# Edge counting with two source halves packed into one number, and ScalarE sharing the source rows

### Which function is being tuned?

```python
x = x + _L0_gnn_ref(_layernorm(x, axis=-1), edge_index, ...)   # two attention layers over the edges
x = x + _L0_ffn_ref(_layernorm(x, axis=-1)[None], ...)[0]
# inside the graph layer, twice:
e = leaky_relu(a_src[src] + a_dst[dst])
ex = exp(e - segment_max(e, dst)[dst])
alpha = ex / (segment_sum(ex, dst)[dst] + EPS)
out = segment_sum(alpha[:, :, None] * h[src], dst)
```

### What was edited?

The columns of sources are halved. A source in the upper half (from 625) has 625 subtracted, and its one-hot row holds 6144 in place of 1, so that one PSUM number of 625 columns carries both halves' counts. A constant product sets the accumulator to an offset first. A group of 36 columns is counted into two PSUM banks, two groups by turns; then ScalarE splits off the upper count by rounding (`round_off`), and VectorE adds both counts to the tile's row of 1,250 in SBUF (`unpack`), from which the logarithm is taken. VectorE makes the destination one-hots, six columns in one compare with the column innermost, and 25 of each 36 source rows; ScalarE makes the other 11 in two passes each. Before the counting, VectorE works out halves and weights of all edges and clears three rows; the arithmetic of the tiles' bounds is adapted to groups of 36 columns.

```diff
-CHUNKS_COUNTED = ((1024, N - 1024), (0, 512), (512, 512))
+GROUP = 36
+EDGES = GROUP * P
+RADIX = 6144.0
+LEVEL = (1229.0, 90.0)
+ROUND = 1.5 * 2.0 ** 23
+HALF_PADDED = 628
+CHUNKS_HALF = ((0, 512), (512, HALF - 512))
-    XS, XT, RING, PAIR = 4, 3, 3, 2
-    GROUP = PAIR * BLOCK
-    EBP = EB + 1
-    ETP = EBP * BLOCK
+    XS, XT, RING, PIECE = 4, 3, 3, 6
+    PIECES = GROUP // PIECE
+    ETP = ET + GROUP
+    MOST = NT * -(-ET // GROUP)
+    ON_ACT = (2, 2, 2, 2, 2, 1)
+    assert len(ON_ACT) == PIECES and PIECES % RING == 0
...
+    one_dst = mem("one_dst", [P, RING, P, PIECE], F16)
+    apart = mem("apart", [P, 2, HALF_PADDED], F16)
+    spread = mem("spread", [P, P, PIECE], F16)
+    from_tile = mem("from_tile", [P, GROUP], F16)
+    level = mem("level", [P, BANK], F16)
+    minus_level = mem("minus_level", [P, P], F16)
...
-        def counts(j):
-            at = 3 * (j % 2)
-            return banks[:, at:at + 3, :].rearrange("p b n -> p (b n)")
+        def counts(g):
+            return banks[:, ds(2 * (g % 2), 2), :].rearrange("p b n -> p (b n)")[:, 0:HALF]
...
+        def place(b, i):
+            return ((b + 1) % RING) * PIECE + i
+        def ring(b):
+            return (b + 1) % RING
...
+                eng.tensor_scalar(upper[:, :], src[:, 0:ET], float(HALF), None, ALU.is_ge).then_inc(casts, 1)
+                eng.wait_ge(casts, 5)
+                eng.tensor_scalar(worth[:, 0:ET], upper[:, :], RADIX - 1.0, 1.0, ALU.mult, ALU.add)\
+                   .then_inc(casts, 1)
+                eng.scalar_tensor_tensor(src[:, 0:ET], upper[:, :], -float(HALF), src[:, 0:ET],
+                                         ALU.mult, ALU.add).then_inc(casts, 1)
+                eng.wait_ge(casts, 7)
+                eng.tensor_scalar(minus_src[:, :], src[:, :], -1.0, None, ALU.mult).then_inc(minus_ready, 1)
+                eng.tensor_scalar(minus_worth[:, :], worth[:, :], -1.0, None, ALU.mult).then_inc(minus_ready, 1)
...
+            def rows_of(j, g, at, b):
+                eng.wait_ge(free, PIECES * g + b + 1)
+                eng.tensor_tensor(one_dst[:, ring(b), :, :], spread[:, :, :],
+                                  from_tile[:, b * PIECE:(b + 1) * PIECE].unsqueeze(1)
+                                  .to_broadcast([P, P, PIECE]), ALU.is_equal).then_inc(dst_ready, 1)
+                for i in range(PIECE - ON_ACT[b]):
+                    col = at + (b * PIECE + i)
+                    eng.tensor_scalar(one_src[:, place(b, i), 0:HALF], const["iota"][:, 0:HALF],
+                                      src[:, ds(col, 1)], worth[:, ds(col, 1)], ALU.is_equal, ALU.mult)\
+                       .then_inc(src_ready, 1)
+            def unpack(g, tile):
+                lower, upper_half = number[:, ds(tile, 1), 0:HALF], number[:, ds(tile, 1), HALF:N]
+                eng.wait_ge(above_ready, g + 2)
+                eng.scalar_tensor_tensor(rest[:, :], above[:, :], -RADIX, counts(g + 2), ALU.mult, ALU.add)\
+                   .then_inc(bank_read, 1)
+                eng.scalar_tensor_tensor(upper_half, above[:, :].unsqueeze(1), float(EDGES // 2), upper_half,
+                                         ALU.add, ALU.add).then_inc(number_ready, 1)
+                eng.wait_ge(bank_read, g + 3)
+                eng.scalar_tensor_tensor(lower, rest[:, :].unsqueeze(1), float(EDGES // 2), lower,
+                                         ALU.add, ALU.add).then_inc(number_ready, 1)
             def finish(j):
                 eng.wait_ge(ln_ready, j + 1)
-                eng.scalar_tensor_tensor(ln_c[:, j, :], lns[:, :], NONE_TIMES, lns[:, :],
+                eng.scalar_tensor_tensor(ln_c[:, j, 0:N], lns[:, :], NONE_TIMES, lns[:, :],
                                          ALU.mult, ALU.min).then_inc(out_ready, 1)
+            def clear(tile):
+                eng.memset(number[:, tile, :], 0.0).then_inc(cleared, 1)
...
+            for tile in range(3):
+                clear(tile)
+            eng.wait_ge(cleared, 3)
+            eng.memset(number[:, 0, 0:1], 0.0).then_inc(number_ready, 2)
+            eng.wait_ge(casts, 7)
+            eng.wait_ge(levels, 3)
+            eng.memset(from_tile[:, 0:1], 0.0).then_inc(dst_ready, 1)
             for j, first, last, shift in spans(eng, True):
...
+                with eng.Fori(first, last) as g:
+                    at = first_column(g, shift)
+                    eng.wait_ge(dst_ready, PIECES * g + 1)
+                    eng.tensor_scalar(from_tile[:, :], dst[:, ds(at, GROUP)], -float(j * P), None, ALU.add)\
+                       .then_inc(from_ready, 1)
+                    eng.wait_ge(from_ready, g + 1)
+                    for b in range(PIECES):
+                        if b == PIECES // 2:
+                            eng.wait_ge(cleared, 3 + max(j - 2, 0))
+                            unpack(g - 1, tile_of(j, g, first))
+                        rows_of(j, g, at, b)
                 if j == 0:
                     weigh(NT - 1)
                     logits()
+                    eng.memset(ln_c[:, :, N:NP], -MASK).then_inc(ln_pads, 1)
                 if 1 <= j <= KC:
                     second_weights(j - 1)
                 if j == KC + 1:
                     eng.wait_ge(v2_hi, 1)
                     eng.scalar_tensor_tensor(v2[1][:, :, :], v2f[:, :, :], S_TURN, v2[0][:, :, :],
                                              ALU.mult, ALU.subtract).then_inc(v2_lo, 1)
-                if j >= 1:
-                    finish(j - 1)
+                if 2 <= j:
+                    finish(j - 2)
+                if 2 <= j < NT - 1:
+                    clear((j - 2) % 3)
+            unpack(last - 1, (NT - 1) % 3)
+            finish(NT - 2)
             finish(NT - 1)
...
+            def round_off(g):
+                eng.wait_ge(count_done, g + 2)
+                eng.activation(rounded[:, :], counts(g + 2), ACT.Copy, bias=ROUND, scale=1.0 / RADIX)\
+                   .then_inc(rounded_ready, 1)
+                eng.wait_ge(rounded_ready, g + 2)
+                eng.wait_ge(number_ready, 2 * g + 4)
+                eng.activation(above[:, :], rounded[:, :], ACT.Copy, bias=-ROUND).then_inc(above_ready, 1)
+            def log(j, g):
+                eng.wait_ge(number_ready, 2 * g + 4)
                 if j >= 1:
                     eng.wait_ge(out_ready, j)
-                eng.activation(lns[:, :], counts(j)[:, 0:NP], ACT.Ln, bias=const["none"][:, 0:1], scale=2.0)\
+                eng.activation(lns[:, :], number[:, j % 3, :], ACT.Ln, bias=const["none"][:, 0:1], scale=2.0)\
                    .then_inc(ln_ready, 1)
...
-            eng.wait_ge(minus_ready, 1)
-
+            eng.wait_ge(minus_ready, 2)
+            eng.activation(apart[:, 0, 0:1], const["one"][:, 0:1], ACT.Copy).then_inc(act_ready, 2)
             for j, first, last, shift in spans(eng, True):
...
+                with eng.Fori(first, last) as g:
+                    at = first_column(g, shift)
+                    for b in range(PIECES):
+                        if b == PIECES // 2:
+                            round_off(g - 1)
+                        eng.wait_ge(free, PIECES * g + b + 1)
+                        for i in range(PIECE - ON_ACT[b], PIECE):
+                            k = sum(ON_ACT[0:b]) + i - (PIECE - ON_ACT[b])
+                            col = at + (b * PIECE + i)
+                            eng.wait_ge(act_ready, sum(ON_ACT) * g + (k + 1 if k else 2))
+                            eng.activation(apart[:, k % 2, 0:HALF], const["iota"][:, 0:HALF],
+                                           ACT.Abs, bias=minus_src[:, ds(col, 1)]).then_inc(apart_ready, 1)
+                            eng.wait_ge(apart_ready, sum(ON_ACT) * g + k + 1)
+                            eng.activation(one_src[:, place(b, i), 0:HALF], apart[:, k % 2, 0:HALF],
+                                           ACT.Relu, bias=worth[:, ds(col, 1)],
+                                           scale=minus_worth[:, ds(col, 1)]).then_inc(act_ready, 1)
                 if j == 0:
                     read_h(NT - 1)
                 if j == KC + 1:
...
                     eng.wait_ge(a_turn, 1)
                     eng.activation(a_turned[:, :], a_out[0:HEADS * NT, 0:P], ACT.Copy).then_inc(a_kept, 1)
                 if j >= 1:
-                    log(j - 1)
-            log(NT - 1)
+                    log(j - 1, first)
+            round_off(last - 1)
+            log(NT - 1, last)
...
+            eng.wait_ge(weighted_ready, NT - 1)
+            eng.wait_ge(h_read, NT - 1)
+            eng.wait_ge(levels, 3)
+            eng.wait_ge(bounds_ready, 2)
+            def open_counts(g, stop):
+                for a, n in CHUNKS_HALF:
+                    mm = eng.matmul(counts(g)[:, a:a + n], minus_level[:, :], level[:, 0:n],
+                                    start=True, stop=stop, skip_group_check=True)
+                return mm
```

(145 more changed lines are left out.)

### Where does the old version spend its time?

How to read it: one execution, slowest core, us unless ns; L and a number is a source line. 1 busy time by engine, 2 the same in 40 slices (tenths; PEclk the granted TensorE clock), 3 DMA queues, 4 the chain that set the end, 5 groups by cost and what they waited for, 6 DMA issues and landing times. The chain is left out here.

```text
span 1842.3 us, 29924 instructions
## 1 busy us (share of the span) xinstructions
PE 1709.9 (93%) x9906; PEld 998.0 (54%) x9906; DVE 1112.9 (60%) x1768; ACT 838.4 (46%) x1299; POOL 266.2 (14%) x116
## 2 busy tenths in 40 slices
PE   6898898699999989999998999999999969998999
PEld 3444444366655646555553555665556536665555
DVE  7989888589999846433321455555555556665301
ACT  2267777688888737311111333333333325655200
POOL 1000000378888514000000000000000000000000
PEclk9999999899999989999999999999999989999999
DMA  4001000011222240121100211112121225440111
GB/s 167 18 26 46 18 17 9 0 29 36 48 33 35 20 148 1 52 78 40 38 26 26 68 68 67 67 67 67 67 67 67 67 87 185 148 146 30 57 64 49
DMA packets 49731, 108.41 MB, mean 59 GB/s; under 512 B 16638, under 2 KB 18776, under 8 KB 49532
## 3 DMA queue, kind: packets, MB, share of 16 engines
q1 hardware_dynamic: 49596, 107.38, 19.1%
q10 hardware_dynamic: 64, 0.08, 0.0%
HBM read 79.02 MB, written 28.43 MB: 58 GB/s over the span
## 5 line engine op out<-in xcount | busy, mean ns | idle before, releaser
L874 POOL TENSOR_TENSOR base<-s_row,ln_c 128x1250 f32<-128x1250 f32 x80 | 227.7, 2849 | 54.1 <-DVE top L929 53.3
L773 PE MATMUL fs<-one_src,one_dst 128*128 x1062 | 204.7, 341 | 19.4 <-DVE one_src L625 14.0
L93 PE MATMUL di_l<-x2t_hi,ph_hi 128*128 128x512 f16 (+1 forms) x576 | 196.6, 341 | 5.2 <-POOL p L1491 3.8
L94 PE MATMUL di_l<-x2t_lo,ph_hi 128*128 128x512 f16 (+1 forms) x576 | 196.6, 341 | 0.0
L95 PE MATMUL di_l<-x2t_hi,ph_lo 128*128 128x512 f16 (+1 forms) x576 | 196.6, 341 | 0.0
L998 PE MATMUL at_o<-pt,h 128*128 128x384 f32 (+1 forms) x480 | 185.9, 525 | 0.0
L625 DVE TENSOR_SCALAR one_src<-iota,src 128x1250 f16 x354 | 166.3, 544 | 20.8 <-PE fs L773 15.0
L773 PEld LDWEIGHTS fs<-one_src,one_dst 128*128 x1062 | 101.5, 96 | 121.4 <-issue 97.3
L93 PE MATMUL co_c<-ps_hi,hid_hi 128*128 128x305 f16 (+1 forms) x384 | 115.0, 299 | 20.3 <-DVE ps_lo L1793 19.7
L985 PE MATMUL at_t<-ident,q 128*128 128x128 f32 x800 | 107.3, 283 | 28.5 <-ACT q L908 27.8
L1550 DVE SCALAR_TENSOR_TENSOR pt_lo<-di_t,pt_hi 128x1280 f16<-128x1280 f32 x32 | 47.7, 1492 | 140.5 <-ACT pt_hi L1504 140.5
(11 more groups left out here) (254 smaller groups left out, 3252.9 us busy)
## 6 DMA issues: line engine op xcount, KB each, us to landing
logits_t<-lg SPq DMA_DIRECT2D x32, 625.0 KB, 3.6
logits_in<-logits_t SPq DMA_DIRECT2D x32, 625.0 KB, 4.6
phf<-in_phi SPq DMA_DIRECT2D x32, 384.0 KB, 3.9
w2f<-in_w2t SPq DMA_DIRECT2D x16, 384.0 KB, 3.9
s_row<-a_rows SPq DMA_DIRECT2D x9, 640.0 KB, 5.6
ew1f<-in_fw SPq DMA_DIRECT2D x6, 768.0 KB, 5.2
wf<-in_fw SPq DMA_DIRECT2D x12, 384.0 KB, 5.0
xs<-in_x SPq DMA_DIRECT2D x10, 384.0 KB, 4.5
```

The source lines that it names most:

```text
L93: eng.matmul(out, lh, rh, start=first, stop=False, skip_group_check=True)
L94: eng.matmul(out, lh, rl, start=False, stop=False, skip_group_check=True)
L773: mm = eng.matmul(counts(j)[:, a:a + n], one_dst[:, ds(slot(pair, m) + i, 1), :], one_src[:, ds(slot(pair, m) + i, 1), a:a + n], start=Fal ...
L874: eng.tensor_tensor(base[:, k % 2, 0:N], s_row[:, head % 2, 0:N], ln_c[:, j, 0:N], ALU.add)\
```

### What were the times without the change?

| | us |
|---|---|
| median of three runs | 1846.33 |
| lowest and highest run | 1840.74 and 1846.54 |
| profiled execution, its own time | 1844.12 |
| span of its profile | 1842.3 |
| TensorE busy in the span | 1709.9 (93%) |
| VectorE busy | 1112.9 (60%) |
| ScalarE busy | 838.4 (46%) |
| first count matmul starts, last one starts | 111.5 and 345.0 |

### What was predicted before the run?

ScalarE was to bound the counting at about 22 us a tile: ten tiles about 220 us from 108 us, plus about 7, end near 335 instead of 348.3; less 2 us preparation, some 12 us gained: 1834 us, range 1811 to 1858.

### Faster or slower?

Slower: a run takes 0.81% more time than it did.

The changed kernel took 1859.87 us (median of four runs, 1858.81 to 1861.5) against 1845.82 us before: a ratio of 1.0081, with a 95% interval of 1.0066 to 1.0096. It is slower by 14 us, where 12 us less was forecast, and just outside the range. The profiled execution took 1858.81 us with a span of 1857.0 us.

The account below looks back on a forecast made before the run.

Parts of the forecast that it names:

- about 22 us for ScalarE: Counting, per tile: eleven pairs 18.6 us, two rounding passes 1.6, the logarithm 1.3, with gaps about 22 us.
- about 18 us for VectorE: Counting, per tile: 25 source compares 8.2 us, destination compares 3.0, unpacking 2.4, final pass 1.5, clearing and second weights 2.7.
- ScalarE's costs: Source rows in the counting: 625 columns about 0.8 us a pass, an Abs and Relu pair 1.7 us.
- VectorE's costs: Compares in the counting: 0.33 us for 625 columns, about 0.5 us for each of six destination compares.
- the forecast of a slower kernel: VectorE's source compare loses its rate: 0.55 us each, 24 us a tile, about 1857 us; slower was given 0.20.
- TensorE stopped being the bound: Counting matmuls: the packing halves TensorE's columns, about 11 us a tile, so it stops being the bound.
- The start: Before the counting: VectorE's added preparation costs 2 us; the tiles were counted from 108 us on.
- The end: After the ten tiles: rounding, unpacking, logarithm and final pass add about 7 us, the stage ending near 335 us.

### Why was the prediction wrong?

**The step that failed.** The prediction added up each engine's work for a tile, found about 22 us for ScalarE and about 18 us for VectorE, and took the larger sum as the tile's time, ten times 22. The sums were nearly right (25.34 us less the idle times below leaves 22.4 and 18.5), but neither engine could run at its own pace, because the change makes them wait for each other. In the middle of a group of 36 columns, which is one tile, VectorE's unpacking needs ScalarE's rounding, and at the end of a tile ScalarE's logarithm needs VectorE's final pass, which writes the logarithm before it to `ln_c` and so empties the only logarithm buffer. ScalarE's first half of a group and VectorE's second half so form one chain of 25.34 us, longer than either engine's own work. ScalarE stood idle for 2.98 us in a steady tile, VectorE for 6.86.

**This is the main cause, and it was shown.** With a second logarithm buffer added to the changed kernel, and nothing else, it took 1834.18 us instead of 1859.87, and a tile 21.96 us instead of 25.34; ScalarE was then busy 22.24 of 24 us. Moving one of ScalarE's row pairs (the Abs and the Relu that make one source row) out of the chain, with neither engine's work changed, brought 1849.15 us. Taking a row from ScalarE outside the chain and giving it to VectorE brought nothing, 1860.17 us, but 15 us once the second buffer was there, 1819.1 us. That the buffer is the only remedy was not shown: the final pass stands behind all of VectorE's rows of a tile though its input was ready 22 us earlier, and no run moved it forward.

**ScalarE's costs were nearly right.** The prediction put a pass over 625 columns at about 0.8 us and a pair at 1.7. Measured were 0.805 for the Abs, 0.911 for the Relu and 1.75 for the pair. The Relu, 0.106 us longer, reads two operands per partition (bias and scale) where the Abs reads one. The Trainium skill, page "ScalarE: Activation LUTs", section "What ACT_TABLE_LOAD costs", gives 0.833 ns an element, 186 ns fixed, and about 93 ns for each such operand; by that an estimate is 0.80 us for the Abs and 0.89 for the Relu, and the trace agrees.

**VectorE's costs were right too, and the forecast of a slower kernel had the wrong mechanism.** The prediction feared that the second operand of VectorE's source compare (the weight of the half) would cost it its rate, and a tile so take 24 us with VectorE as the bound. It did not: four rows take 1.50 us and five 1.86, so one adds 0.36 us where 0.33 was estimated and 0.55 feared. The time feared, 1857 us, nearly came, for another reason. Six destinations in one compare, 0.5 us estimated, took 0.55 alone and 0.47 before the next instruction started.

**TensorE stopped being the bound, though its time was not halved.** Its columns were, but from 120 to 340 us it was busy 132.56 us where it had been 197.89, a third less, at a mean granted clock of 0.80 where it had been 1.00. In one tile a column of edges took 0.52 us between 196.2 and 199.5 us, at a granted clock of 0.50, as long as the 1,250 sources had taken before at 1.00; from 199.7 us on it took 0.26 us, at 0.99. That lower clock is not what made the kernel slower: from 118 to 356 us TensorE waited 98.1 us for source rows and ScalarE only 2.2 us for TensorE, and with the second buffer the counting ran at about the same clock, 0.82.

**The start was undersized.** Some 2 us of added preparation were forecast; the first count matmul came 7.0 us later. The tiles' bounds are ready 1.5 us later, and behind them VectorE clears three rows of 1,250 at 1.10 us each with gaps of 0.21 us, and starts its first group 1.9 us after the last of the small writes that follow. Read from the trace alone, without a run that takes the clears away.

**The end was undersized.** Rounding, unpacking, logarithm and final pass were put at 7 us; from the last count matmul to the end of the final pass it is 9.1 us, against 3.3 before, because the second-last tile's logarithm and final pass stand in that chain as well. That, too, is read from the trace.

**Where it came close, it was partly chance.** The forecast had the stage end at 335 us, or 337 with its 2 us of preparation; with the second buffer it ended at 339.4. So the close match of 1834.18 with the 1834 predicted is partly chance. Two of the prediction's sums were also slightly off: from 348.3 to 335 us, less 2, is a gain of 11.3 us, so 1835, and ten tiles of 24 us in the feared case give about 1855, not 1857.

### What carries over to other kernels?

When a change makes two engines hand work to each other both ways within one iteration, adding up each engine's work gives only a lower bound; follow the chain from one iteration to the next through every wait, and count single buffers, and each engine's program order, as edges of it. In this trace the loop showed as two engines, neither full, each with a wait of nearly constant length on the other; work taken off one engine outside the chain was worth nothing, and a second buffer at the right place was worth 26 us. Rebalance only after the loop is broken: here the same row was worth nothing before and 15 us after.

### What did the hardware show besides?

- With the destinations' one-hots laid out column innermost, TensorE reads its weights at a step of six elements. Such a weight load took 0.124 us at least and 0.126 in the median, against 0.096 us for loads of contiguous weights in the same stretch. No run changed the layout alone, and what the longer load costs was not measured; TensorE's waits in the counting were for source rows, 98.1 us between 118 and 356 us.
- TensorE's granted clock was 1.00 from 229 to 253 us in the kernel before, with TensorE busy 21.67 of 24 us, and 0.86 in the same stretch after, with 12.52 busy: part of it ran at the lower of the two levels, 1.2 instead of 2.4 GHz, and part at the upper. In one tile TensorE began at a granted clock of 0.50 after standing idle 4.76 us for rows, and was at 0.99 later in the same run of work. In the kernel with both the second buffer and ten rows on ScalarE this stretch had 0.86 too, and that kernel was the fastest.
